# A pass over 27 chunks with the steps of all five engines in a new order: an early-fusion network with a mixture of experts on Trainium2

## Chip, cores and metric

One core of one Trainium2 chip. The metric is the device time of one execution in microseconds (us), the median of several runs. The core has TensorE (PE, with its weight loads as PEld), VectorE (DVE), ScalarE (ACT), GpSimd (POOL) and SyncE (SP, which here only issues transfers). Each engine works through its own list of instructions in order; between engines only semaphores count.

## The reference, cut to what matters

An image of 16 x 128 x 60 x 108 is turned into tokens by a 7 x 7 convolution of stride 3, text tokens are added (16 x 848 tokens of 128 features), a recurrent mixer of four layers follows, and last a mixture of experts. The change lies in the last part:

```python
shared = silu(xt @ sw1) * (xt @ sw3) @ sw2
scores = xt @ gate_w.T
_, idx = top_k(scores + biases, 2)
topv, _ = top_k(scores, 2)
p = sigmoid(topv); p = p / sum(p)
h = silu(einsum('td,edh->eth', xt, w1)) * einsum('td,edh->eth', xt, w3)
y = einsum('eth,ehd->etd', h, w2)
out = einsum('te,etd->td', comb, y) + shared     # comb: p at the chosen experts
h = h + out                                      # xt is layernorm(h)
```

There are 13568 tokens, 8 experts of width 256, and one shared expert.

## The kernel before, in words

Four stages follow one another: the convolution (to about 590 us of the span), the mixer (to about 1872), the **chunk pass** (`moe_front`, about 1883 to 2289) and the tiles (`moe_tiles`, to the end). The chunk pass is what the change touches.

**Chunks, groups, batches.** The 106 blocks of 128 tokens are taken in 27 chunks of 4 blocks (the last has 2); two chunks are a group (14 groups, NGRP); groups 0 to 6 are the first batch, 7 to 13 the second (GRP_CUT is 0, 7, 14). For each chunk q the pass normalises the tokens, stores the normalised rows to HBM, computes the shared expert and stores its sum with the tokens (base rows). For each group b it computes gate scores, picks two experts per token, weighs them and ranks the tokens by their pair of experts. When a batch is ranked, each token gets its slot; the rows are then loaded again block by block (`load_moved`, SP) and scattered by slot (`sort_moved`, an indirect DMA issued by GpSimd). The 56 blocks of the first batch are scattered during the chunk pass, those of the second during the tiles, which read the sorted rows.

**The steps of a chunk**, in the order of the data:
- TensorE `rows_of` (L1358, 4 transposes), VectorE `statistics` (L1155 to L1162), GpSimd root (L1049, a power of -0.5), VectorE `shifted` (L1166), ScalarE `normed` (L1106, four activations that read `root` and `shift` and write `xnrow`), SP store of xn_rows (L1024).
- TensorE `features` (L1367, transposes back), ScalarE `features` (L1095, L1098: xnT and n_hi), VectorE `features_lo` (L1177).
- TensorE `up` in two halves, each six matmuls of 512 columns (L1321 to L1323, through the helper `three`), ScalarE `gated` (L1083, silu), VectorE `product` (L1150), ScalarE `hidden_hi` (L1089), VectorE `hidden_lo` (L1172), TensorE `down` (twelve matmuls into `acc`), ScalarE `summed` (L1079), TensorE `rows_back` (L1329, L1330, again into `acc`), ScalarE `base` (L1073), SP store of base rows (L1033).

**The steps of a group**: TensorE `scores` (L1377), VectorE `choose` (L1188 to L1220), ScalarE `sigmoids` (L1115), TensorE `ranks` (L1386, L1388), VectorE `place` (L1257 to L1260) and `weigh` (L1230 to L1248), GpSimd copies of the token ids (L1056). `place` reads the onehot that `choose` writes and the bank that `ranks` and `scores` share. At the end of a batch VectorE does `slots` (L1267 to L1284), TensorE `table` (L1396) and VectorE `tabulate` (L1290, L1291).

**What sets the order.** Every engine has a loop `for i in ITER` (i from -2 to 32), one chunk per turn, in which each step is written at a fixed distance from i. So TensorE's turn is `up(i)`, `ranks`, `rows_back(i-2)`, `rows_of(i+2)`, `features(i+1)`, `down(i-1)`, `scores`; ScalarE's `gated(i)` twice, `base(i-2)`, `hidden_hi(i)` twice, `features(i+1)`, `summed(i-1)`, `normed(i+2)`, `sigmoids`; VectorE's is

```python
if b is not None: place(b)          # b = group_at(i, 3), each second turn
product(i, 0), product(i, 1)
choose(group_at(i, 2)); weigh(b)
statistics(i + 2)
hidden_lo(i, 0), hidden_lo(i, 1)
features_lo(i + 1)
shifted(i + 2)
```

GpSimd does root(i+2), the ids of a group, then the scatters of `sorted_at(i)`. `sorted_at` gives four blocks for each i from 18 to 31. SP issues the loads of `sorted_at(i+1)`, the store of xn_rows(i+2), and the base rows of group (i-4)/2. A load waits for the scatter of eight blocks earlier, a scatter for its load.

Of the kernel before, what the change touches and what calls it, by code (L numbers as in the profile page):

```python
# [15 lines left out]
I32 = mybir.dt.int32  # L16
U32 = mybir.dt.uint32
ALU = mybir.AluOpType
# [4 lines left out]
NB, D = 16, 128  # L23
# [835 lines left out]
def moe_front(nc, sems, mem, spent, s_filled, tok, p, stage, s_stage, rows_by_token, rows_by_slot, wcat, shared, ident, slot, pair_tab,  # L859
# [112 lines left out]
    def blocks(q):  # L972
        return min(CB, BLK - CB * q)
# [7 lines left out]
    def group_chunks(b):  # L981
        return range(2 * b, min(2 * b + 2, NCHUNK))
# [7 lines left out]
    def has(q):  # L990
        return 0 <= q < NCHUNK

    def group_at(i, lag):

        return (i - lag) // 2 if (i - lag) % 2 == 0 and 0 <= (i - lag) // 2 < NGRP else None
# [12 lines left out]
    with nc.Block() as block:  # L1008
        @block.sync
        def _(sp):  # L1010
            sp.wait_ge(s_filled, 16 * BATCHES)
            for i in ITER:
                for j in sorted_at(i + 1):
                    if j == 0:
                        for s, n in zip(s_xn_out, stored(2 * GRP_CUT[1], 3)):
                            sp.wait_ge(s, n)
                        for s, n in zip(s_base_out, stored(2 * GRP_CUT[1], 4)):
                            sp.wait_ge(s, n)
                    load_moved(sp, j)
                if has(i + 2):  # L1020
                    q = i + 2
                    n = blocks(q)
                    sp.wait_ge(s_xnrow, q + 1)
                    sp.dma_start(rows_by_token[CB * q:CB * q + n, :, 0:D].rearrange("g t d -> t g d"), xnrow[q % 3][:, 0:n, :]  # L1024
                                 ).then_inc(s_xn_out[q % 3], 16)
                b = group_at(i, 4)
                if b is not None:
                    sp.wait_ge(s_base, chunks_until(b))
                    sp.wait_ge(s_id, chunks_until(b))
                    sp.wait_ge(s_p, b + 1)  # L1030
                    for q in group_chunks(b):
                        n = blocks(q)
                        sp.dma_start(rows_by_token[CB * q:CB * q + n, :, D:ROW].rearrange("g t d -> t g d"),  # L1033
                                     brow[q % 4][:, 0:n, :]).then_inc(s_base_out[q % 4], 16)
            for s, n in zip(s_xn_out, stored(NCHUNK, 3)):
                sp.wait_ge(s, n)
            for s, n in zip(s_base_out, stored(NCHUNK, 4)):
                sp.wait_ge(s, n)

        @block.gpsimd  # L1040
        def _(pool):
            for k in range(4):
                nc.gpsimd.memset(brow[k][:], 0.0).then_inc(s_pad, 1)
            pool.wait_ge(s_pad, 4)
            for i in ITER:
                if has(i + 2):
                    q = i + 2
                    pool.wait_ge(s_var, q + 1)
                    nc.gpsimd.tensor_tensor(root[q % 2][:], var[q % 2][:], minus_half[:], ALU.pow).then_inc(s_root, 1)  # L1049
                b = group_at(i, 2)  # L1050
                if b is not None:
                    for q in group_chunks(b):
                        n = blocks(q)
                        if q >= 4:
                            pool.wait_ge(s_base_out[q % 4], 16 * (q // 4))
                        nc.gpsimd.tensor_copy(brow[q % 4][:, 0:n, R_ID - D].bitcast(I32), ids[:, CB * q:CB * q + n]  # L1056
                                              ).then_inc(s_id, 1)
                for j in sorted_at(i):
                    if j == 0:
                        pool.wait_ge(s_slot, 1)  # L1060
                    sort_moved(pool, j)

        @block.scalar
        def _(act):
            op = nc.scalar.activation

            def base(q):
                act.wait_ge(s_rowps, q + 1)
                act.wait_ge(s_pad, 4)
                if q >= 4:  # L1070
                    act.wait_ge(s_base_out[q % 4], 16 * (q // 4))
                n = blocks(q)
                op(brow[q % 4][:, 0:n, 0:D], acc[:, 0:n * D].rearrange("t (g d) -> t g d", d=D), ACT.Copy).then_inc(s_base, 1)  # L1073

            def summed(q):
                act.wait_ge(s_acc, q + 1)
                if q:
                    act.wait_ge(s_rowps, q)
                op(total[:, 0:blocks(q) * D], acc[:, 0:blocks(q) * D], ACT.Copy).then_inc(s_total, 1)  # L1079

            def gated(q, h):
                act.wait_ge(s_up, HALVES * q + h + 1)
                op(silu[h][:, 0:blocks(q) * D], gate_ps[h][:, 0:blocks(q) * D], ACT.Silu).then_inc(s_silu, 1)  # L1083

            def hidden_hi(q, h):
                act.wait_ge(s_prod, HALVES * q + h + 1)
                if q:
                    act.wait_ge(s_acc, q)
                op(h_hi[h][:, 0:blocks(q) * D], prod[h][:, 0:blocks(q) * D], ACT.Copy).then_inc(s_hhi, 1)  # L1089

            def features(q):
                act.wait_ge(s_t2, q + 1)
                if q >= 3:
                    act.wait_ge(s_gate, (q - 3) // NCH + 1)
                op(xnT[q % 3][:, 0:blocks(q) * D], n_ps[:, 0:blocks(q) * D], ACT.Copy).then_inc(s_xnT, 1)  # L1095
                if q >= 2:
                    act.wait_ge(s_up, HALVES * (q - 1))
                op(n_hi[q % 2][:, 0:blocks(q) * D], n_ps[:, 0:blocks(q) * D], ACT.Copy).then_inc(s_nhi, 1)  # L1098
# [16 lines left out]
                op(silu_s[:, 0:n], top_r[:, 0:n, 0:2], ACT.Silu)  # L1115
                op(tanh_s[:, 0:n], top_r[:, 0:n, 0:2], ACT.Tanh, scale=0.5).then_inc(s_prob, 1)

            for i in ITER:
                if has(i):
                    for h in range(HALVES):  # L1120
                        gated(i, h)
                if has(i - 2):
                    base(i - 2)
                if has(i):
                    for h in range(HALVES):
                        hidden_hi(i, h)
                if has(i + 1):
                    features(i + 1)
                if has(i - 1):
                    summed(i - 1)  # L1130
                if has(i + 2):
                    normed(i + 2)
                if group_at(i, 2) is not None:
                    sigmoids(group_at(i, 2))

        @block.vector
        def _(dve):
# [8 lines left out]

            def product(q, h):
                dve.wait_ge(s_silu, HALVES * q + h + 1)
                w = blocks(q) * D
                tt(prod[h][:, 0:w], lin_ps[h][:, 0:w], silu[h][:, 0:w], ALU.mult).then_inc(s_prod, 1)  # L1150

# [138 lines left out]
                nc.vector.tensor_copy(pair_tab[:, k, 0, :], score_ps[0:1, 0:D])  # L1290
                ts(pair_tab[:, k, 1, :], score_ps[0:1, D:2 * D], 1.0, None, ALU.add).then_inc(s_tab, 1)  # L1291

            for i in ITER:
                b = group_at(i, 3)
                if b is not None:
                    place(b)
                    if b + 1 in GRP_CUT:
                        slots(GRP_CUT.index(b + 1) - 1)
                if has(i):
                    for h in range(HALVES):  # L1300
                        product(i, h)
                if group_at(i, 2) is not None:
                    choose(group_at(i, 2))
                if b is not None:
                    weigh(b)
                if has(i + 2):
                    statistics(i + 2)
                if has(i):
                    for h in range(HALVES):
                        hidden_lo(i, h)  # L1310
                if has(i + 1):
                    features_lo(i + 1)
                if has(i + 2):
                    shifted(i + 2)
                if b is not None and b + 1 in GRP_CUT:
                    tabulate(GRP_CUT.index(b + 1) - 1)

        @block.tensor
        def _(pe):
# [76 lines left out]
                    mm = nc.tensor.matmul(score_ps[0:1, e * D:(e + 1) * D], tile_e[:, e:e + 1], ident[:], start=True, stop=True)  # L1396
                mm.then_inc(s_tabps, 1)

            tabled = 0
            for i in ITER:  # L1400
                if has(i):
                    for h in range(HALVES):
                        up(i, h)
                if group_at(i, 3) is not None:
                    ranks(group_at(i, 3))
                if has(i - 2):
                    rows_back(i - 2)
                if has(i + 2):
                    rows_of(i + 2)
                if has(i + 1):  # L1410
                    features(i + 1)
                if has(i - 1):
                    down(i - 1)
                b = group_at(i, 3)
                if b is not None and b + 1 in GRP_CUT:
                    tabled += 1
                    table(tabled - 1)
                b = group_at(i, 1)
                if b is not None:
                    if tabled:  # L1420
                        pe.wait_ge(s_tab, tabled)
                    scores(b)


def moe_tiles(nc, sems, mem, out, rows_by_slot, wcat, ident, pair_tab, s_slot, s_sorted, load_moved, sort_moved):
# [247 lines left out]
```

## Time and profile before

| | |
|---|---|
| median of 3 runs | 2790.51 us (2790.4 to 2794.33) |
| the profiled execution | 2796.9 us |
| its span in the profile | 2795.0 us |
| busy over the span | PE 2522.4 (90%), PEld 1975.0, DVE 2064.1 (74%), ACT 1564.2 (56%), POOL 814.6 us |
| mean granted TensorE clock | 0.944 of full speed |

The span is the time between the first and the last instruction of one execution; the execution's own time is 1.9 us longer. Shares of busy time are means over four unlike stages. The granted clock is given as a share of 2.4 GHz; TensorE runs at that or at half of it, and a number between is a mean over a stretch. A row of a timeline gives the start and the duration; neighbouring instructions on an engine overlap, so what an instruction costs its engine is read from start to start. The bracket at the end is the idle time ahead of it and what ended that.

### The profile page before, as it was taken

The numbers are of one execution on the slowest core, as the hardware profiler recorded it, in microseconds if no ns is written. First come the engines' busy times: TensorE is split into PE (matmuls) and PEld (weight loads), VectorE is DVE, ScalarE is ACT, GpSimd is POOL, SyncE is SP. The second block draws the span as 40 slices with busy tenths as digits, with TensorE's granted clock in tenths as the row PEclk, the third lists the DMA queues.
The fourth block names the chain that finished last, engine by engine and source line by source line (L and its number), as shares of the span: only waits on it lengthen the run. The fifth ranks groups of instructions, "written<-read, shape, count | busy, mean of one in ns | idle before, by whom it ended". The sixth has DMA issues, their size and how long they took to land. (4 is left out here: it accounts for less than half of the span.)

```text
span 2795.0 us, 41095 instructions
## 1 busy us (share of the span) xinstructions
PE 2522.4 (90%) x12776; PEld 1975.0 (71%) x12776; DVE 2064.1 (74%) x5770; ACT 1564.2 (56%) x3270; POOL 814.6 (29%) x1298
## 2 busy tenths in 40 slices
PE   7999999959999998999999899976776759999997
PEld 7999999936656565656656565655665648888886
DVE  8877777647778787877788787865565657777776
ACT  4333333347777777777777777754443425555553
POOL 2211111122232424232232324221111356633332
PEclk9999999969999999999999999997887879999999
DMA  4333333275000000000000000000111464522220
GB/s 150 103 101 100 98 100 101 75 234 169 1 1 1 1 1 1 1 1 1 1 1 1 1 1 1 1 5 27 43 31 52 118 187 135 151 71 58 62 65 25
DMA packets 122145, 158.97 MB, mean 57 GB/s; under 512 B 14700, under 2 KB 96772, under 8 KB 121040
## 3 DMA queue, kind: packets, MB, share of 16 engines
q1 hardware_dynamic: 111728, 135.25, 17.1%
q0 software_dynamic: 10208, 21.10, 2.2%
q8 instruction: 110, 1.80, 0.3%
q14 instruction: 99, 0.81, 0.1%
HBM read 99.81 MB, written 60.01 MB: 57 GB/s over the span
## 5 line engine op out<-in xcount | busy, mean ns | idle before, releaser
L290 PE MATMUL conv<-x_hi,w_hi 128*128 128x360 f32 (+1 forms) x1120 | 361.9, 323 | 18.6 <-DVE x_lo L238 18.6
L292 PE MATMUL conv<-x_hi,w_lo 128*128 128x360 f32 (+1 forms) x1120 | 362.3, 324 | 0.0
L291 PE MATMUL conv<-x_lo,w_hi 128*128 128x360 f32 (+1 forms) x1120 | 361.7, 323 | 0.0
L563 POOL TENSOR_SCALAR rs_shift<-mv 106x4 f32<-106x4 f32 x192 | 67.6, 352 | 827.7 <-DVE mv L707 826.1
L644 ACT ACTIVATE rows<-ps,rs_shift,rs_r 106x128 f32<-106x128 f32 x768 | 289.4, 466 | 31.6 <-POOL rs_shift L569 31.6
L719 DVE SCALAR_TENSOR_TENSOR u<-m,dw,u 128x424 f32<-128x424 f32 x384 | 252.3, 657 | 54.2 <-ACT u L669 46.8
L577 PE MATMUL ps<-xx_hi,w_hi 128*128 128x424 f32 x512 | 261.7, 511 | 4.9 <-ACT keep L681 1.8
L1494 ACT ACTIVATE tile_silu<-tile_up 128x256 f32<-128x256 f32 x320 | 123.1, 385 | 235.8 <-PE tile_up L1570 235.8
L613 PE MATMUL ps<-u,kh_w 128*128 128x424 f32 x512 | 235.5, 564 | 15.0 <-ACT u L659 14.6
L1482 POOL DMA_INDIRECT out<-tile_out,tile_rows x160 | 157.6, 985 | 267.5 <-DVE tile_out L1534 246.0
L290 PEld LDWEIGHTS conv<-x_hi,w_hi 128*128 128x128 f32 x1120 | 211.9, 189 | 18.6 <-issue 18.6
L629 PE MATMUL ps<-hid,w 128*128 128x424 f32 x512 | 219.9, 522 | 1.7 <-ACT hid L681 1.7
L566 POOL TENSOR_TENSOR rs_r<-rs_v,minus_half 106x4 f32<-106x4 f32 x192 | 210.4, 1096 | 16.0
L149 POOL TENSOR_SCALAR x_sums<-x_stage 128x20 f32<-128x20 f32 x144 | 86.2, 598 | 435.6 <-DVE x_lo L241 241.0
L1515 DVE SCALAR_TENSOR_TENSOR tile_hid<-tile_silu,tile_rows,tile_up 128x256 f32<-128x256 f32 x320 | 153.9, 481 | 79.4 <-ACT tile_silu L1494 73.6
L291 PEld LDWEIGHTS conv<-x_lo,w_hi 128*128 128x128 f32 x1120 | 211.5, 189 | 0.0
L292 PEld LDWEIGHTS conv<-x_hi,w_lo 128*128 128x128 f32 x1120 | 211.0, 188 | 0.0
L703 DVE BATCH_NORM_STATS2 stats<-ps 106x6 f32<-106x128 f32 x768 | 170.2, 285 | 53.6 <-PE ps L594 53.6
L174 ACT ACTIVATE x_hi<-x_stage 128x360 fp32r<-128x360 f32 x96 | 48.5, 505 | 238.6 <-PE conv L292 216.7
L578 PE MATMUL ps<-xx_lo,w_hi 128*128 128x424 f32 x512 | 182.0, 355 | 0.0
L579 PE MATMUL ps<-xx_hi,w_lo 128*128 128x424 f32 x512 | 181.3, 354 | 0.0
L681 ACT ACTIVATE hid<-ps,b1f 128x424 f32<-128x424 f32 x256 | 156.0, 622 | 41.5 <-PE ps L579 40.7
(228 smaller groups left out, 6488.1 us busy)
## 6 DMA issues: line engine op xcount, KB each, us to landing
x_stage<-in_x SPq DMA_DIRECT2D x144, 360.0 KB, 3.0
tile_rows<-rows_by_slot SPq DMA_DIRECT2D x160, 130.0 KB, 2.1
e<-rows_by_token SPq DMA_DIRECT2D x106, 130.0 KB, 2.4
rows_by_slot<-pad_row SPq DMA_DIRECT2D x1, 10790.0 KB, 45.3
rows_by_slot<-pad_row SPq DMA_DIRECT2D x1, 10010.0 KB, 74.9
rows_by_token<-base_rows SPq DMA_DIRECT2D x26, 264.0 KB, 3.8
rows_by_token<-xn_rows SPq DMA_DIRECT2D x26, 256.0 KB, 2.6
e<-in_e SPq DMA_DIRECT2D x3, 1152.0 KB, 8.8
```

Of the source, the lines that this page charges most:

```text
L290: nc.tensor.matmul(out, w_hi[:, j, w, :], v_hi, start=first, stop=False)
L291: nc.tensor.matmul(out, w_hi[:, j, w, :], v_lo, start=False, stop=False)
L292: mm = nc.tensor.matmul(out, w_lo[:, j, w, :], v_hi, start=False, stop=last)
L566: nc.gpsimd.tensor_tensor(w.r[:], w.v[:], nhalf[:], ALU.pow).then_inc(w.root, 1)
L577: nc.tensor.matmul(out, w_hi, hi, start=True, stop=False)
L578: nc.tensor.matmul(out, w_hi, lo, start=False, stop=False)
L579: return nc.tensor.matmul(out, w_lo, hi, start=False, stop=stop)
L613: nc.tensor.matmul(to, kh_w[:, i, cols], w.u[:], start=True, stop=True).then_inc(w.kh, 1)
L629: nc.tensor.matmul(side, w2[:, i, j, :], w.hid[j], start=(j == 0), stop=(j == HT - 1)).then_inc(w.down, 1)
L644: ins = op(w.rows[:, g, :], w.side[0:G, g * D:(g + 1) * D], ACT.Identity, bias=w.shift[:, g:g + 1], scale=w.r[:, g:g + 1])
L703: ins = nc.vector.bn_stats(w.stats[:, g, :], w.side[0:G, g * D:(g + 1) * D])
L719: stt(out=w.u[:], in0=w.m[:, j:j + CH], scalar=dw[:, i, j:j + 1], in1=w.u[:], op0=ALU.mult, op1=ALU.add).then_inc(w.dw, 1)
```

## The change

The loops over single chunks go; each engine gets a loop over bodies g of two chunks, in which every step stands at its own place and distance. No step is added or taken away, and none changes in itself, but `product`, which gets one more wait. In numbers of a body: TensorE does `up` half 0 of chunk 2g-2 before, and half 1 after, `rows_back`, `rows_of` and `features`; VectorE takes up products of chunks 2g-3 and 2g-2, `choose`, `place` and `weigh` of group g-2 all in one body. On GpSimd the root of chunk q now stands right ahead of the scatters of `sorted_at(q)`, where it was the root of q+2. SP issues base rows one turn earlier. `tabulate` of a batch moves to the head of the next group's `choose`, `table` to ahead of its `scores`, with the wait for `tabulate` behind it.

```diff
@@ SP
-                b = group_at(i, 4)
+                b = group_at(i, 3)
@@ GpSimd (rooted, numbered, sort_some: the old steps as functions)
+            for g in range(NGRP + 3):
+                group(g - 2, numbered)
+                chunk(2 * g, rooted)
+                sort_some(2 * g)
+                chunk(2 * g + 1, rooted)
+                sort_some(2 * g + 1)
@@ ScalarE
+            for g in range(NGRP + 2):
+                chunk(2 * g - 1, features)
+                chunk(2 * g - 2, gated, 1)
+                chunk(2 * g - 3, summed)
+                chunk(2 * g, normed)
+                chunk(2 * g - 1, gated, 0)
+                chunk(2 * g - 2, hidden_hi, 0)
+                chunk(2 * g - 2, hidden_hi, 1)
+                chunk(2 * g, features)
+                chunk(2 * g - 1, gated, 1)
+                chunk(2 * g - 3, base)
+                group(g - 1, sigmoids)
+                chunk(2 * g - 2, summed)
+                chunk(2 * g - 1, hidden_hi, 0)
+                chunk(2 * g + 1, normed)
+                chunk(2 * g, gated, 0)
+                chunk(2 * g - 1, hidden_hi, 1)
+                chunk(2 * g - 2, base)
@@ VectorE
             def product(q, h):
                 dve.wait_ge(s_silu, HALVES * q + h + 1)
+                if q:
+                    dve.wait_ge(s_hlo, HALVES * (q - 1) + h + 1)
...
+            def placed(b):
+                place(b)
+                if b + 1 in GRP_CUT:
+                    slots(GRP_CUT.index(b + 1) - 1)
+
+            def chosen(b):
+                if b in GRP_CUT[1:]:
+                    tabulate(GRP_CUT.index(b) - 1)
+                choose(b)
+
+            for g in range(NGRP + 2):
+                group(g - 2, chosen)
+                chunk(2 * g - 4, hidden_lo, 0)
+                chunk(2 * g - 4, hidden_lo, 1)
+                chunk(2 * g - 1, statistics)
+                chunk(2 * g - 3, product, 0)
+                chunk(2 * g - 2, features_lo)
+                chunk(2 * g - 3, product, 1)
+                chunk(2 * g - 1, shifted)
+                group(g - 2, placed)
+                chunk(2 * g - 3, hidden_lo, 0)
+                group(g - 2, weigh)
+                chunk(2 * g, statistics)
+                chunk(2 * g - 3, hidden_lo, 1)
+                chunk(2 * g - 2, product, 0)
+                chunk(2 * g - 1, features_lo)
+                chunk(2 * g - 2, product, 1)
+                chunk(2 * g, shifted)
+            tabulate(BATCHES - 1)
@@ TensorE
+            def scored(b):
+                if b in GRP_CUT[1:]:
+                    k = GRP_CUT.index(b) - 1
+                    table(k)
+                    pe.wait_ge(s_tab, k + 1)
+                scores(b)
+
+            for g in range(NGRP + 3):
+                chunk(2 * g - 3, up, 1)
+                chunk(2 * g - 1, rows_of)
+                chunk(2 * g - 2, features)
+                chunk(2 * g - 5, rows_back)
+                group(g - 2, ranks)
+                chunk(2 * g - 4, down)
+                chunk(2 * g - 2, up, 0)
+                chunk(2 * g - 4, rows_back)
+                chunk(2 * g, rows_of)
+                chunk(2 * g - 1, features)
+                chunk(2 * g - 2, up, 1)
+                group(g - 1, scored)
+                chunk(2 * g - 3, down)
+                chunk(2 * g - 1, up, 0)
+            table(BATCHES - 1)
```

`chunk(q, step, ...)` does the step if 0 <= q < 27, `group(b, step)` if 0 <= b < 14. The removed lines are the loops over i, told above.

## Rows read from the trace of the kernel before

**Rows 1.** Windows: stretch, its length, busy PE, PEld, DVE, ACT, POOL, clock, DMA, GB/s
```profile
1993.50:2021.10 27.60, 20.08 (x109) 17.16 (x109) 16.86 (x98) 11.98 (x27) 3.02 (x4) 0.88 0.14 40
```

**Rows 2.** Waits over 1900 to 2270 us: total us, times, longest
```profile
PE up L1321 <- DVE mn_lo L1177: 90.4, 25, 5.3
DVE pair_ranked L1257 <- PE scores_ps L1388: 72.3, 12, 6.8
...
DVE prod L1150 <- ACT silu L1083: 62.3, 28, 7.1
```

**Rows 3.** Timeline of VectorE, two iterations: start us, duration us, engine, line, what
```profile
2001.18 0.21 DVE L1188 TENSOR_TENSOR biased<-scores_ps,gate_b 128x64 f32<-128x64 f32 x1
...
2006.06 0.89 DVE L1155 BATCH_NORM_STATS2 stats<-tok_rows_ps 128x6 f32<-128x128 f32 x4
...
2014.75 0.39 DVE L1257 TENSOR_TENSOR pair_ranked<-scores_ps,pair_count 128x224 f32<-128x224 f32 x1 [5.32 <-PE scores_ps L1388]
...
2017.33 0.17 DVE L1230 TENSOR_SCALAR score_sig_near<-score_tanh 128x16 f32<-128x16 f32 x1
...
2019.56 0.89 DVE L1155 BATCH_NORM_STATS2 stats<-tok_rows_ps 128x6 f32<-128x128 f32 x4
...
2020.97 1.29 DVE L1172 TENSOR_TENSOR h_lo<-prod,h_hi 128x512 fp32r<-128x512 f32 x2
2022.18 0.68 DVE L1177 TENSOR_TENSOR mn_lo<-xn_ps,mn_hi 128x512 fp32r<-128x512 f32 x1
```

**Rows 4.** Timeline of TensorE, steps at full clock; last, scores at the lower clock
```profile
1911.74 0.50 PE L1321 MATMUL up<-mn_hi,s_hi 128*128 128x512 f32 x1 [1.31 <-DVE mn_lo L1177]
...
1914.61 0.39 PE L1329 MATMUL shared_acc<-mident,total 128*128 128x128 f32 x2
...
1991.20 1.85 PE L1377 MATMUL scores_ps<-gate_w,mxn 128*128 128x8 f32 x16
...
1999.74 0.38 PE L1329 MATMUL shared_acc<-mident,total 128*128 128x128 f32 x2
...
2001.53 0.60 PE L1358 MATMUL tok_rows_ps<-mident,tok 128*128 128x128 f32 x4
...
2002.47 0.47 PE L1321 MATMUL shared_acc<-h_hi,s_hi 128*128 128x512 f32 x1
...
2013.76 0.96 PE L1388 MATMUL scores_ps<-pair_onehot,prefix 128*128 128x224 f32 x8
...
2116.14 3.58 PE L1377 MATMUL scores_ps<-gate_w,mxn 128*128 128x8 f32 x16 [6.34 <-DVE tile_experts L1291]
```

**Rows 5.** Timeline, roots of chunks 3, 16, 17, 18, 20, 26; the last scatter
```profile
1909.11 1.01 POOL L1049 TENSOR_TENSOR mroot<-mvar,m_minus_half 128x4 f32<-128x4 f32 x1 [7.65 <-DVE mvar L1162]
...
1909.51 1.29 DVE L1172 TENSOR_TENSOR h_lo<-prod,h_hi 128x512 fp32r<-128x512 f32 x2 [0.48 <-ACT h_hi L1089]
...
2092.38 1.38 POOL L1049 TENSOR_TENSOR mroot<-mvar,m_minus_half 128x4 f32<-128x4 f32 x1 [12.76 <-DVE mvar L1162]
...
2113.91 1.38 POOL L1049 TENSOR_TENSOR mroot<-mvar,m_minus_half 128x4 f32<-128x4 f32 x1 [19.88 <-DVE mvar L1162]
...
2132.78 1.38 POOL L1049 TENSOR_TENSOR mroot<-mvar,m_minus_half 128x4 f32<-128x4 f32 x1 [17.49 <-DVE mvar L1162]
...
2160.95 1.38 POOL L1049 TENSOR_TENSOR mroot<-mvar,m_minus_half 128x4 f32<-128x4 f32 x1 [12.74 <-DVE mvar L1162]
...
2244.34 1.41 POOL L1049 TENSOR_TENSOR mroot<-mvar,m_minus_half 128x4 f32<-128x4 f32 x1 [6.82 <-DVE mvar L1162]
...
2287.73 0.96 POOL L848 DMA_INDIRECT rows_by_slot<-e,slot  x1 [0.30 <-issue]
```

**Rows 6.** SP's queue at chunk 20; loads of the sort (L843), issue to landing
```profile
2164.31 0.37 SPq L1024 DMA_DIRECT2D rows_by_token<-xn_rows  x1
2164.79 1.04 SPq L1033 DMA_DIRECT2D rows_by_token<-base_rows  x2
...
DMA to landing us min/median/max: 2.0/3.3/3.9
```

More of the change, by code:

```diff
@@ L991, in has, with chunk, group @@
         return 0 <= q < NCHUNK
+    def chunk(q, step, *more):
+        if has(q):
+            step(q, *more)
+    def group(b, step):
+        if 0 <= b < NGRP:
+            step(b)
     def group_at(i, lag):
@@ L1044, in _, with rooted, numbered, sort_some @@
             pool.wait_ge(s_pad, 4)
[L1045 to L1057, printed above, removed]
+            def rooted(q):
+                pool.wait_ge(s_var, q + 1)
+                nc.gpsimd.tensor_tensor(root[q % 2][:], var[q % 2][:], minus_half[:], ALU.pow).then_inc(s_root, 1)
+            def numbered(b):
+                for q in group_chunks(b):
+                    n = blocks(q)
+                    if q >= 4:
+                        pool.wait_ge(s_base_out[q % 4], 16 * (q // 4))
+                    nc.gpsimd.tensor_copy(brow[q % 4][:, 0:n, R_ID - D].bitcast(I32), ids[:, CB * q:CB * q + n]
+                                          ).then_inc(s_id, 1)
+            def sort_some(i):
                 for j in sorted_at(i):
@@ L1116, in sigmoids @@
                 op(tanh_s[:, 0:n], top_r[:, 0:n, 0:2], ACT.Tanh, scale=0.5).then_inc(s_prob, 1)
[L1118 to L1134, printed above, removed]
+            for g in range(NGRP + 2):
[16 more added lines that the diff above has]
+                chunk(2 * g - 2, base)
         @block.vector
@@ L1291, in tabulate @@
                 ts(pair_tab[:, k, 1, :], score_ps[0:1, D:2 * D], 1.0, None, ALU.add).then_inc(s_tab, 1)
[L1293 to L1316, printed above, removed]
+            def placed(b):
[25 more added lines that the diff above has]
+            tabulate(BATCHES - 1)
         @block.tensor
@@ L1397, in table @@
                 mm.then_inc(s_tabps, 1)
[L1399 to L1422, printed above, removed]
+            def scored(b):
[20 more added lines that the diff above has]
+            table(BATCHES - 1)
 def moe_tiles(nc, sems, mem, out, rows_by_slot, wcat, ident, pair_tab, s_slot, s_sorted, load_moved, sort_moved):
```

## The prediction, made before the changed kernel ran

> **What bounds the kernel now.** I read the profile in the order windows, waits, timelines. The chunk pass is about 400 us of the 2795 us span, and in it no engine is full: in two of its chunks, 27.6 us, TensorE is busy 20.1 us at a granted clock of 0.88, VectorE 16.9, ScalarE 12.0, GpSimd 3.0 [rows 1]. So the pass is held by a chain, and the waits say which: over the pass VectorE sat idle 72.3 us until the ranks matmuls were done and 62.3 us until ScalarE's silu was [rows 2]. In the old order one iteration is one chunk: `up` needs `features_lo`, VectorE's next to last step; `product` needs `up` and silu, and is VectorE's first big step. So TensorE waits for VectorE and then VectorE for TensorE, once per chunk. In every second iteration `place`, at the head of VectorE's list, waits for `ranks` instead, queued behind the whole `up`: 5.32 us in [rows 3]. In sum 134.6 us of VectorE's 370 us in the window of [rows 2].
>
> **VectorE's work in a body.** From [rows 3], start of a step to start of the next: `choose` 4.88 (2001.18 to 2006.06), `place` with two products 2.58, `weigh` 2.23, `statistics` 1.41, two `hidden_lo` 1.21. A product has the shape of a `hidden_lo`, and so has `features_lo`: two products 1.21, `place` 1.37, `features_lo` 0.60; for `shifted` I put 0.1. A body of two chunks: 4.88 + 1.37 + 2.42 + 2.23 + 2.82 + 2.42 + 1.20 + 0.2 = 17.5 us. That nothing was forgotten shows in [rows 2]: 370 - 134.6 = 235 us over 13.4 bodies is 17.6.
>
> **TensorE's work in a body**, at the full clock, from [rows 4]: twelve `up` matmuls took 2.87 (1911.74 to 1914.61), so 24 take 5.7; the 12 of `down`, the same shape and pace, 2.8; `rows_back` 1.79 twice; `rows_of` with `features` 0.94 twice; `scores` 1.85; `ranks` 0.96 and its first matmul, 1.1. Sum 17.0 us. So the floor is VectorE's 17.5 us, with TensorE only 0.5 under it.
>
> **Does the new order reach it?** I laid the four lists beside each other, VectorE's body beginning at 0. `hidden_lo` of chunk 2g-4 ends at 6.1 and frees `down`, TensorE 6.2 to 7.7; `features_lo` ends at 8.7, TensorE then does `up` half 0 to 10.3, `rows_back`, `rows_of`, `features`, `up` half 1 to 14.5, `scores` to 16.4, `down` to 17.8, `up` of the next chunk to 19.2 and so on round to 24.2, where the next `hidden_lo` ended at 23.6. What VectorE wants has been ready before: ranks (needed 9.4, done at about 6), silu (needed 15.6, ready 11.6; needed 25.0, ready 20.5), n_hi (needed 16.2, ready 14.2), scores (needed 17.5, ready 16.4). The shortest margin is the root: var at 7.5, pow 1.4, wanted at 9.3. The new wait in `product`, on `hidden_lo` of the chunk before, is on VectorE's own earlier instruction with at least one other step between: nothing. ScalarE has 13 us of work in 17.5. GpSimd's list costs nothing here. I take 17.9 us per body: the floor plus 0.4 for refills; bounds 17.5 (no waits at all) and 21 (TensorE's present 20.1 us at its present mixed clock, plus its remaining waits).
>
> **The first 18 chunks**, told by the roots on GpSimd, one per chunk [rows 5]. Up to the root of chunk 3 (1909.11) the start-up chain is the same: no change (bounds -3 and +3). From there to chunk 17 are seven bodies. Before: to 2113.91, with some 7.5 us for `slots` of the first batch (21.5 us between the roots of 16 and 17; the other 13 intervals average 14.1). After: 7 x 17.9 + 7.5 + 4.1, the last for the table: TensorE now waits ahead of `scores` of group 7 for `tabulate`, which stands at the head of VectorE's `chosen`, and VectorE then waits for those scores, 3.58 us at the lower clock [rows 4]. 137 us against 204.8: -67.9. Then chunk 17 to 18: 7.6 us against 18.9, as the old order had its table stall there: -11.3. Root of chunk 18 at about 2053.6.
>
> **Chunks 18 to 26, beside the sort: here the change takes something back.** GpSimd's list was root(i+2), four scatters of set i; it is root(q), scatters of set q, root(q+1). SP's list still issues the loads of set q only after the store of xn_rows(q), and that needs root(q). The scatters used to have two chunks of lead; now there is a loop through two queues. One turn: from a root's start to SP's store 3.36 (2160.95 in [rows 5] to 2164.31 in [rows 6]), less 0.37 for a root of 1.01, since VectorE then stands at `shifted` and does nothing else, and less some 0.2 for the steps VectorE now has between: 2.8. Store to next issue 0.48, the first load 3.3 to landing [rows 6], four scatters at 1.26 [rows 5] 5.0, a handover 0.1: 11.7 us. For an odd chunk SP also issues two stores of base rows (1.04) ahead of the loads [rows 6], and GpSimd has two copies, for which I put 0.5: 13.2. Mean 12.5 (rounded up), so 8 turns take 100 us where VectorE alone would give 8 x 8.95 = 72, and where before took 111.6: -11.6. By the landing's ends, 2.0 and 3.9, the stretch is 90 to 105. TensorE does its 20 us of mixed-clock work inside 25 and does not decide.
>
> The roots come in two lengths, 1.01 and 1.38 us. The one at 1909.11 began while VectorE was idle until 1909.51 and took 1.01; the ordinary ones, which begin as VectorE goes on to `hidden_lo`, took 1.38 [rows 5]; `hidden_lo` reads two SBUF tensors. The Trainium skill, SBUF — State Buffer, section SBUF: two separate sides, says that GpSimd and VectorE hold one pair of ports as an exclusive lock and that a VectorE operation with two SBUF inputs keeps out a GpSimd operation that reads SBUF. By that rule a fuller VectorE would push GpSimd's steps back, which speaks against this change; were each root of the sort loop 1.38, the sum would be 3 us longer. The trace agrees as to the two lengths.
>
> **The tail.** Before, the last root (2244.34) was followed by 32 scatters up to 2288.7: 44.4 us. Nothing else ends later; the next stage starts from there. After, 24 are left: first start 6.1 us after the root, 24 x 1.265 = 30.4, and about 2 for SP, which must store a late group's base rows ahead of a set of loads: 38.5, -5.9 (bounds 36.5 and 44.4).
>
> **Sum** -67.9 - 11.3 - 11.6 - 5.9 = -96.7. The profiled execution took 2796.9 us (span 2795.0 and 1.9 around it), which gives 2700; the median of the runs is 6.4 below that execution, so I say 2694. The tile stage keeps its instructions: nothing.
>
> **Rivals.**
> - *TensorE decides in the first part* (15%). It has 0.5 us to spare per body. If its clock stays at 0.82 to 0.88, a body is 21 us: 7 x 3.1 = +22, 2716. For it: today its gaps are followed by slow stretches. Against it: after the change its longest gap in a body is about 1 us, where the longest at `up` was 5.3 [rows 2]. The Trainium skill, TensorE: Matmul & The Clock Gate, section What's actually happening, says that the slow state is the default and that activity releases it; by it a body with short gaps should run at the full clock, and the sum stands.
> - *The sort loop doesn't gate* (10%): root and scatters overlap in a way I don't see. 8 x 8.95: 28 less, 2666.
> - *Transfers are slower in the loop* (9%), as loads now come right behind 520 KB of stores. Landing 2 us later: +16, 2710.
> - *Slower than before* (3%). TensorE never leaves the lower clock. The scores at 3.58 against 1.85 us show a factor of 1.9 [rows 4]; 17.0 us become about 31. Seven bodies and 11.6 are 229 (+24), chunk 17 to 18 -5, the sort chunks 8 x 15.5 = 124 (+12), the tail as before: 2821. It decides once a body exceeds the present 28.2 us (197.3 over seven), TensorE being 1.66 times slower than at full clock throughout. Against it: even today's clock is 0.88 with 7.6 us of idling.
> - *No effect* (3%): a cross-engine order I misread still closes the loop per chunk, and a body stays at 28.2: 2790.
>
> **Chances.** The forecast has 60%, its own range 2681 to 2712. The range over the cases: down to the sort loop not gating, 2664, up past the TensorE case, 2726; only the last two rivals and the ends of the others lie outside. 0.2%, 5.6 us, is about what a measurement of this kernel can tell from no change: faster 95%, the same 2%, slower 3% (the no-effect case is split between faster and same).
>
> **What would show it.** In the profile after: roots 17.5 to 18.5 us apart per two chunks up to chunk 17; VectorE's waits for silu and ranks nearly gone; TensorE's clock above 0.95 there. From chunk 18, roots 11.5 to 13.5 apart, and a wait of GpSimd's scatters for the loads, absent today; VectorE's `shifted` waiting for the root. The last root near 2154, the last scatter near 2192. Wrong would be: roots still 14 apart (order misread), 9 apart beside the sort (no loop), or idle time at `up` with a clock of 0.85.

## The result, and the profile after

The changed kernel takes 2700.66 us (median of 4 runs, 2697.77 to 2705.15), the kernel before 2790.56: a ratio of 0.9676, 95% interval 0.9659 to 0.9693. The profiled execution took 2701.88 us with a span of 2700.1. The forecast was 2694, in a range of 2664 to 2726.

**Bodies before the sort.** Windows of the changed kernel, two bodies in mid pass and one beside the sort; columns as in [rows 1]:

```profile
1930.80:1948.70 17.90, 17.16 (x113) 15.13 (x112) 17.06 (x99) 11.80 (x26) 2.65 (x4) 1.00 0.22 61
1970.00:1988.00 18.00, 17.23 (x116) 15.30 (x115) 17.09 (x101) 12.23 (x27) 2.65 (x4) 1.00 0.25 70
2054.00:2079.50 25.50, 21.75 (x101) 18.65 (x101) 14.72 (x83) 10.69 (x26) 10.41 (x12) 0.73 0.39 114
```

A body now takes 17.46 us (below) where it took 28.2. TensorE is busy 17.2 us in windows of 17.9 and 18.0 us, which is 16.7 us to a body; it was busy 20.1 us in 27.6 [rows 1], 20.5 to a body, with the same matmuls: its granted clock went from 0.88 to 1.00. In the last row, beside the sort, a body is longer than the window of 25.5 us, VectorE is busy 14.7 us in it and the clock is down to 0.73.

The waits over the chunks before the sort (1900 to 2040 us):

```profile
POOL mroot L1055 <- DVE mvar L1180: 125.0, 15, 13.7
...
PE scores_ps L1400 <- DVE tile_experts L1309: 6.1, 1, 6.1
...
PE up L1344 <- DVE mn_lo L1195: 3.7, 5, 0.8
DVE biased L1206 <- PE scores_ps L1400: 3.7, 1, 3.7
```

Both waits of VectorE in [rows 2], for ranks and for silu, are gone. What is left is above all one wait of 3.7 us for the scores of group 7, once. TensorE's wait at `up` comes to 3.7 us; before, from 1900 us up to the root of chunk 17 as here, it was 55.0. Over the whole pass (1900 to 2250 us) VectorE waits 0.4 us for ranks and never for silu, and TensorE 6.1 us at `up`, against 90.4 in [rows 2].

**One body on VectorE**, timeline:

```profile
1939.13 0.17 DVE L1180 TENSOR_SCALAR mvar<-mean_var 128x4 f32<-128x4 f32 x1
1939.21 0.69 DVE L1168 TENSOR_TENSOR prod<-up,silu 128x512 f32<-128x512 f32 x1
1939.82 0.68 DVE L1195 TENSOR_TENSOR mn_lo<-xn_ps,mn_hi 128x512 fp32r<-128x512 f32 x1
1940.41 0.68 DVE L1168 TENSOR_TENSOR prod<-up,silu 128x512 f32<-128x512 f32 x1
1941.01 0.15 DVE L1184 SCALAR_TENSOR_TENSOR mshift<-mean_var,mroot 128x4 f32<-128x4 f32 x1
1941.08 0.38 DVE L1275 TENSOR_TENSOR pair_ranked<-scores_ps,pair_count 128x224 f32<-128x224 f32 x1
...
1942.44 0.69 DVE L1190 TENSOR_TENSOR h_lo<-prod,h_hi 128x512 fp32r<-128x512 f32 x1
1943.05 0.17 DVE L1248 TENSOR_SCALAR score_sig_near<-score_tanh 128x16 f32<-128x16 f32 x1
```

Product 0.61, `features_lo` 0.59, product 0.60, `shifted` 0.07, `place` 1.36, `hidden_lo` 0.61: start to start, with no bracket of idle time anywhere.

**The roots** (L1055 now), one per chunk: chunks 3, 15, 16, 17, 18, 19, 26, then the last scatter of the first batch:

```profile
1904.46 1.01 POOL L1055 TENSOR_TENSOR mroot<-mvar,m_minus_half 128x4 f32<-128x4 f32 x1 [8.83 <-DVE mvar L1180]
...
2009.19 1.01 POOL L1055 TENSOR_TENSOR mroot<-mvar,m_minus_half 128x4 f32<-128x4 f32 x1 [8.59 <-DVE mvar L1180]
...
2024.16 1.38 POOL L1055 TENSOR_TENSOR mroot<-mvar,m_minus_half 128x4 f32<-128x4 f32 x1 [13.69 <-DVE mvar L1180]
...
2039.24 1.01 POOL L1055 TENSOR_TENSOR mroot<-mvar,m_minus_half 128x4 f32<-128x4 f32 x1 [13.71 <-DVE mvar L1180]
...
2046.86 1.38 POOL L1055 TENSOR_TENSOR mroot<-mvar,m_minus_half 128x4 f32<-128x4 f32 x1 [6.34 <-DVE mvar L1180]
...
2061.96 1.05 POOL L1055 TENSOR_TENSOR mroot<-mvar,m_minus_half 128x4 f32<-128x4 f32 x1
...
2154.50 1.04 POOL L1055 TENSOR_TENSOR mroot<-mvar,m_minus_half 128x4 f32<-128x4 f32 x1
...
2193.78 0.96 POOL L848 DMA_INDIRECT rows_by_slot<-e,slot  x1 [0.31 <-issue]
```

Six bodies from chunk 3 to 15 take 104.7 us, 17.46 each. Against [rows 5]:

| stretch | before | forecast | after |
|---|---|---|---|
| root of chunk 0 to 3 | 23.4 | 23.4 | 21.9 |
| 3 to 17 | 204.8 | 136.9 | 134.8 |
| 17 to 18 | 18.9 | 7.6 | 7.6 |
| 18 to 26, beside the sort | 111.6 | 100 | 107.6 |
| 26 to the end of the last scatter | 44.3 | 38.5 | 40.2 |
| sum | 403.0 | 306.4 | 312.2 |

The pass is 90.8 us shorter. The span is 94.9 shorter, as this execution also came 3.2 us earlier to the pass (first root at 1882.5, before 1885.7), and the stage behind it takes 0.9 us less. The code ahead of the pass is the same; over all profiled executions here the first root lies between 1877.4 and 1886.1, so a span can hold up to 9 us in which the pass has no part. The stretches are measured from root to root for that reason.

**The loop beside the sort**, timeline of one turn (chunk 19), GpSimd, VectorE, ScalarE and SP:

```profile
2061.96 1.05 POOL L1055 TENSOR_TENSOR mroot<-mvar,m_minus_half 128x4 f32<-128x4 f32 x1
2063.04 0.16 DVE L1184 SCALAR_TENSOR_TENSOR mshift<-mean_var,mroot 128x4 f32<-128x4 f32 x1 [4.51 <-POOL mroot L1055]
2063.24 1.50 ACT L1121 ACTIVATE xn_rows<-tok_rows_ps,mshift,mroot 128x128 f32<-128x128 f32 x4 [4.47 <-DVE mshift L1184]
2064.77 0.37 SPq L1032 DMA_DIRECT2D rows_by_token<-xn_rows  x1
2065.25 1.05 SPq L1041 DMA_DIRECT2D rows_by_token<-base_rows  x2
2066.34 2.03 SPq L843 DMA_DIRECT2D e<-rows_by_token  x3
2070.65 1.04 POOL L848 DMA_INDIRECT rows_by_slot<-e,slot  x1 [7.64 <-DMA e<-rows_by_token]
...
2074.53 0.96 POOL L848 DMA_INDIRECT rows_by_slot<-e,slot  x1 [0.30 <-issue]
2075.49 0.33 POOL L1062 COPY base_rows<-token_ids 128x4 int32<-128x4 int32 x2
2075.77 1.04 POOL L1055 TENSOR_TENSOR mroot<-mvar,m_minus_half 128x4 f32<-128x4 f32 x1
```

VectorE stood 4.51 us at `shifted`, ScalarE then does `normed`, SP stores 2.81 us after the root began, issues base rows and, at 2066.34, the loads; the first load is 4.3 us on its way, and four scatters later the next root begins, 13.8 us after the one before. In the first turn, chunk 18, the root at 2046.86 is taken up later by VectorE and ScalarE, and SP's store follows 4.99 us after the root began:

```profile
2049.08 0.15 DVE L1184 SCALAR_TENSOR_TENSOR mshift<-mean_var,mroot 128x4 f32<-128x4 f32 x1
...
2051.85 0.36 SPq L1032 DMA_DIRECT2D rows_by_token<-xn_rows  x1
```

The waits of 2040 to 2200 us say the same:

```profile
POOL rows_by_slot L848 <- DMA e<-rows_by_token: 65.9, 11, 8.7
DVE mshift L1184 <- POOL mroot L1055: 36.1, 8, 6.9
```

GpSimd's scatters never waited for loads beside the sort before (roots 18 to 26); now they do, 65.9 us in 11 waits, the last three of them, 7.5 us, in the tail.

### The profile page after: what moved, and what is told of

Same layout as the page of the kernel before. It is cut to its first block and busy times, and to the rows that moved or that the text cites. A ratio compares the mean times of both kernels' runs of the same rounds, so it can differ in the third digit from the quotient of the medians.

```text
span 2700.1 us, 41147 instructions
## 1 busy us (share of the span) xinstructions
PE 2486.2 (92%) x12776; PEld 1952.1 (72%) x12776; DVE 2059.2 (76%) x5770; ACT 1557.9 (58%) x3270; POOL 809.3 (30%) x1298
```

## The experiments

A time with a ratio is the median of four or five executions, the ratio to the kernel before. The other experiments were executed once and are read by their stretches. Each of those stretches varies too: the eight turns from root 18 to 26, 107.6 us in the changed kernel, take 104.1 to 106.5 in e3, e4 and e6, which leave the sort loop as it is.

**e1_loads_ahead**, SP only:

```diff
-                for j in sorted_at(i + 1):
+                for j in sorted_at(i + 2):
```

> The changed kernel, with SP issuing the loads of each scatter set one turn earlier (ahead of the store of xn_rows(q), not behind it). Nothing else differs; GpSimd's list stays root(q), scatters of q, root(q+1). Theory (a loop root, xn_rows, loads, scatters, next root holds chunks 18 to 26): the loop is cut, roots of chunks 18 to 26 span 70 to 80 us instead of 107.6, GpSimd's wait for the loads and VectorE's wait at shifted vanish; the tail stays at 40; the time falls by 28 to 37 us, to about 2667. Rival (the stretch is slow because of traffic, GpSimd's own scatter work or TensorE's low clock there): all that stays, so the time stays within 6 us of 2700.

2661.17 us, ratio 0.9523 (0.9496 to 0.9550). Roots of chunks 18 to 26 span 70.0 us, tail 36.1. The two roots, then the waits of this kernel over the sort stretch:

```profile
2041.87 1.38 POOL L1055 TENSOR_TENSOR mroot<-mvar,m_minus_half 128x4 f32<-128x4 f32 x1 [6.32 <-DVE mvar L1180]
...
2111.85 1.41 POOL L1055 TENSOR_TENSOR mroot<-mvar,m_minus_half 128x4 f32<-128x4 f32 x1 [0.87 <-DVE mvar L1180]
```

```profile
POOL rows_by_slot L848 <- DMA e<-rows_by_token: 9.4, 4, 3.8
...
PE up L1344 <- DVE mn_lo L1195: 3.2, 4, 1.1
```

VectorE waits for no other engine in that list any more; the same traffic, the same scatters and the same roots take 37.6 us less. The rival, that traffic, scatter work or TensorE's low clock slows the stretch, has fallen: the loop was the cost. The granted clock rose with its end, from 0.87 over the eight turns of the changed kernel to 1.00 here, so the low clock came of the loop. The tail, expected at 40, is 36.1: the first scatter comes 3.5 us behind the last root, in the changed kernel 5.3, and none of the later ones waits for a load; the time fell by 39.5 us, 2.5 more than the top of the range given.

**e7_scatters_behind**, GpSimd only:

```diff
-                sort_some(2 * g)
+                sort_some(2 * g - 2)
...
-                sort_some(2 * g + 1)
+                sort_some(2 * g - 1)
```

> The changed kernel with GpSimd's old distance alone: behind the root of chunk q stand the scatters of set q-2, as before the change; SP as changed. Theory: this too cuts the loop (a root needs no load of its own chunk), sort stretch 70 to 80 us, but 32 scatters are left for the tail, 43 to 45 us instead of 40: 2669 to 2673, 3 to 5 above e1. Rival (traffic or scatter work): 2700 plus the longer tail, 2705.

2674.18 us, ratio 0.9570 (0.9542 to 0.9597); sort stretch 70.0, tail 44.9. The loop can be cut at its other end as well, and to the same length; what differs is the eight more scatters behind the last root. It lies 13 us above e1 rather than 3 to 5. From the first root to the first tile load it takes 285.8 us where e1 takes 275.7: 8.8 of the 10.1 are the tail, since e1's was 4 shorter than expected, and the other 3 us of the medians are not in the pass.

**e2_ahead_five**, e1 and one line more:

```diff
-    SORT_PER = -(-BLK_CUT[1] // (NCHUNK + 6 - SORT_FROM))
+    SORT_PER = 5
```

> As e1_loads_ahead, and five blocks to a set instead of four (12 sets). Theory: with the loop cut, GpSimd has 8.7 us per chunk for a root and 6.3 us of scatters, so the sort stretch stays at 70 to 80 us, and only 16 scatters instead of 24 are left behind the last root; the stage then ends with the last base rows, some 31 us behind the last root, instead of 40: 2656. Rival (the tail is set by VectorE's work of the last groups and not by scatters, or five scatters fill GpSimd): no better than e1.

2657.82 us, ratio 0.9507 (0.9479 to 0.9535). Sort stretch 73.0; last scatter 26.6 us after the last root, but the next stage starts 32.0 after it, since SP's last base rows go out late. Its queue in this kernel, with the first tile load of the next stage behind it:

```profile
2151.43 0.36 SPq L1041 DMA_DIRECT2D rows_by_token<-base_rows  x1
2154.21 0.33 SPq L1491 DMA_DIRECT2D tile_rows<-rows_by_slot  x1
```

SP waited 8.7 us for `weigh` ahead of those base rows, and VectorE had nothing but `place`, `slots` and `weigh` from 2141.3 on. So the end has passed from the scatters to VectorE's work on the last group, as expected. From e1's root of chunk 18 to its first tile load it is 111.3 us, here 104.9. The medians differ by only 3.3 us and their runs overlap.

**e8_base_rows_late**, SP's own part of the change undone:

```diff
-                b = group_at(i, 3)
+                b = group_at(i, 4)
```

> The changed kernel with SP's own part undone: base rows of a group stored one turn later again. In the sort stretch the 1.04 us of these two issues then stand ahead of the loads of even chunks instead of odd ones. Theory: the loop has the same length over two turns, so roots 18 to 26 span 104 to 110 us; the last base rows go out one turn later on SP, and the tail may grow by 0 to 5: 2700 to 2706. Rival (the earlier base rows carry part of the gain, through the ring of four base-row buffers): VectorE or ScalarE waits for stored base rows and bodies before chunk 18 grow beyond 17.5, 2710 or more.

2708.44 us, ratio 0.9686 (0.9657 to 0.9715), 2 us above the range given. Bodies stay at 17.47 and no wait for the four buffers appears: the rival is out. The stretch 18 to 26 takes 110.7; its first turn is 19.3 us (15.1 with the change), as SP waits once, before the first loads, for base rows just stored, and the other seven take 91.3 against 92.5. The experiment also says something of the loads. Here base rows stand ahead of the loads of even chunks, and from the issue of its loads to its first scatter chunk 20, 22 or 24 takes 5.2, 4.6 and 4.8 us, the odd ones 2.8 to 4.1 (and chunk 18, which had waited for those rows to land, 3.0); in the changed kernel the odd chunks have the base rows and take 3.8 to 4.9 us (mean 4.4), the even ones 2.9 to 4.5 (mean 3.9). SP's waits in this kernel over that stretch:

```profile
SPq L1032 <- ACT xn_rows L1121: 83.2, 9, 10.4
SPq L1026 <- DMA rows_by_token<-base_rows: 4.6, 1, 4.6
```

**e10_five_in_loop**, the changed kernel with `SORT_PER = 5` alone, one execution:

> The changed kernel with five blocks to a set, loads not moved: one scatter more per turn. In e2 the same edit, without the loop, moved the sort stretch from 70.0 to 73.0. Theory (here each scatter lies on the loop): 8 turns longer by 1.27 us plus up to 0.4 for one more load to issue, 107.6 becomes 118 to 121; 16 scatters instead of 24 are left, the tail goes from 40 to 30 to 33; the time stays near 2700. Rival (the turn is set by the first load's landing or by VectorE, and scatters overlap it): 107 to 111.

The stretch takes 114.3 us, 6.7 more than with four; tail 27.4; 2701.5 us. More than the rival's 107 to 111, less than my 118 to 121. The expectation was added to 107.6, the longest of the four stretches on record with four blocks; the fifth scatter itself counts nearly in full. From the first scatter of a turn to the next root the eight turns take 50.4 us, with four blocks 40.5: 1.23 us a turn. What is shorter here has no part in the scatters: the ways of the first loads are 31.2 us in sum against 33.1, and SP issued its last two stores of base rows in the loop in 1.05 us, where it took 2.3 in the changed kernel. Over the pass it costs nothing: from the first root to the first tile load 313.0 us, with four blocks 317.4, as the tail is 12.8 shorter.

**e3_more_vector**, one execution. It adds work on scratch data and leaves nothing out:

```diff
+    idle_out = [sb(f"idle_out{k}", [D, CH]) for k in range(2)]
...
+                for k in range(2):
+                    tt(idle_out[k][:], flat_tok[:, 0:CH], flat_tok[:, CH:2 * CH], ALU.mult)
                 choose(b)
```

> The changed kernel with two more products of 128 x 512 (into scratch) at the head of each choose, 14 times: 1.2 us more VectorE work per body. Theory (VectorE's work is the floor of a body in chunks 3 to 17): a body goes from 17.46 to 18.6 to 18.7 us, all of it; in the sort stretch, where VectorE waits for the root anyway, nothing. Rival (a chain through TensorE or ScalarE sets the 17.46, VectorE has slack): 17.5 to 17.9.

Body 18.65 us, +1.19 for 1.2 us of work; the sort stretch 106.5, among the 104.1 to 107.6 of the same loop. VectorE is the floor before the sort and not beside it.

**e4_more_tensor**, one execution; ahead of the matmuls of `up`, behind its waits:

```diff
+                if h == 0 and q % 2 == 0:
+                    for _ in range(16):
+                        nc.tensor.matmul(gate_ps[0][:, 0:D], ident[:], ident[:], is_transpose=True, start=True, stop=True)
```

> The changed kernel with 16 more transposes of 128 columns ahead of the first up of each even chunk: 1.7 us more TensorE work per body at the full clock. Theory (VectorE at 17.46 is the floor, TensorE at 17.0 right below): TensorE now has 18.7 and decides, a body of 18.5 to 19.0 us. If TensorE's real need were lower than my sum, as its rows overlap, the body would grow by less than 1.0. Rival (the floor is a latency chain with TensorE far below it): the body grows by nothing or, as the added work lies on the chain, by the full 1.7.

Body 18.35 us, +0.89, a little under the 18.5 given. Windows and waits of this kernel:

```profile
1970.00:1988.40 18.40, 18.40 (x128) 16.53 (x128) 16.76 (x98) 11.80 (x26) 2.66 (x4) 1.00 0.22 60
```

```profile
DVE stats L1173 <- PE tok_rows_ps L1384: 3.2, 4, 0.8
```

TensorE is now busy in the whole body and VectorE waits for it at `statistics`, 0.8 us a time. With 1.7 us added and 0.9 showing, TensorE had 0.8 us to spare per body; my sum had 0.5.

**e6_two_prods**, one execution: two buffers for each half of `prod`, no wait in `product`:

```diff
-                if q:
-                    dve.wait_ge(s_hlo, HALVES * (q - 1) + h + 1)
-                tt(prod[h][:, 0:w], ...
+                tt(prods[q % 2][h][:, 0:w], ...
...
```

> The changed kernel with the new wait of product gone: prod has two buffers per half, by the parity of the chunk, so it needs no wait for hidden_lo. Theory (the wait costs nothing, VectorE's own earlier instruction is long done): a body stays at 17.46 within 0.1. Rival (a semaphore wait on VectorE costs about 0.1 to 0.2 us each, four per body): 16.9 to 17.1.

Body 17.46. The added wait costs nothing. (2697.6 us in a single execution, against 2697.8 to 2705.2 for the changed kernel.)

**e5_old_order_busy**, one execution, on the kernel before:

```diff
                     scores(b)
+                if 0 <= i < NCHUNK - 1:
+                    pe.wait_ge(s_prod, HALVES * (i + 1))
+                    for _ in range(14 if i % 2 else 40):
+                        nc.tensor.matmul(gate_ps[0][:, 0:D], ident[:], ident[:], is_transpose=True, start=True, stop=True)
```

> The kernel before the change, with idle TensorE time filled: behind down and scores of each chunk 40 (even chunks) or 14 (odd) extra transposes into a free bank, so that TensorE stays busy until the next up. Nothing else is moved. It asks how much of the gain is only the clock. Rival (the gain is mostly TensorE's clock, 0.82 to 0.88 before and 1.00 after): two chunks fall from 28.2 to 22 us or less. Theory (the gain is the order; the clock helps only as up starts faster): 1.0 to 1.3 us less per chunk, so two chunks at 25.5 to 26.5.

Window of this kernel, the stretch of [rows 1], and its waits:

```profile
1993.50:2021.10 27.60, 25.09 (x174) 22.29 (x173) 18.20 (x101) 13.52 (x32) 4.23 (x7) 1.00 0.14 40
```

```profile
DVE pair_ranked L1257 <- PE scores_ps L1388: 11.9, 3, 4.0
...
DVE prod L1150 <- ACT silu L1083: 9.0, 6, 2.3
```

With the clock at 1.00 the old order takes 24.79 us for two chunks against 28.19: 3.4 less, somewhat more than the 1.7 to 2.7 expected, and far from 22. VectorE's two waits stand as before, only shorter (11.9 and 9.0 us in 70, against 18.6 and 12.4 before the filling). So of the 10.7 us that a body gains, 3.4, about a third, came with the clock alone, and the other 7.3 only with the order. The filling may hold TensorE up a little itself, which would make the clock's share somewhat larger; that was not tried. The kernel took 2756.5 us.

**e9_table_early**, e2 with `tabulate` moved:

```diff
-            def chosen(b):
-                if b in GRP_CUT[1:]:
-                    tabulate(GRP_CUT.index(b) - 1)
-                choose(b)
+            def weighed(b):
+                weigh(b)
+                if b + 1 in GRP_CUT[1:-1]:
+                    tabulate(GRP_CUT.index(b + 1) - 1)
...
-                group(g - 2, chosen)
+                group(g - 2, choose)
...
-                group(g - 2, weigh)
+                group(g - 2, weighed)
```

> As e2_ahead_five, and tabulate of the first batch stands right behind weigh of group 6 instead of at the head of choose of group 7. TensorE's table has been done by then, so scores of group 7 can run while VectorE goes on with its body. Theory (the 5.1 us that the roots of chunks 16 and 17 lie farther apart than usual are VectorE's 3.7 us wait for those scores and tabulate itself): 15.1 becomes 10.5 to 12.5 us, the time falls by 3 to 4 us against e2, to about 2654. Rival (TensorE's lower clock behind its 3.8 us wait for tile_expert is what costs): the interval stays above 14.

2652.33 us (5 runs, 2644.82 to 2656.1), ratio 0.9500 (0.9484 to 0.9516). Roots of 16 and 17 are 10.8 us apart (15.1), at the near end of the expected; VectorE's wait for the scores is gone. TensorE's waits of this kernel:

```profile
PE scores_ps L1419 <- DVE tile_expert L1302: 3.8, 1, 3.8
...
PE scores_ps L1400 <- DVE tile_experts L1309: 2.2, 1, 2.2
```

TensorE still waits 3.8 us for `tile_expert`, and its granted clock is 0.50 behind that wait (2015 to 2022 us), but the interval shrank all the same, so the rival is out. From the first root to the first tile load it takes 265.1 us, e2 269.8: 4.7 less, of which 3.9 lie between the roots of 3 and 17. The median is 48 us below that of the changed kernel; against e2's it is 5.5, but the runs of the two overlap.

## Why the prediction was right, and where it was off

- **What bounds the kernel.** Right: the chain `features_lo`, `up`, silu, `product`, once per chunk. Its waits (134.6 us of VectorE in [rows 2]) are gone, and e5 shows that they are not TensorE's clock in disguise.
- **VectorE's 17.5 us as the floor, 17.9 taken.** The body is 17.46, the floor itself; the 0.4 us for refills was not there. In e3 a body grows by just the work that is added to VectorE. The check of the floor against the waits came out by luck: it took 13.4 bodies of 27.6 us, where a body is 28.2, and left the 7.5 us of `slots` in. Put right it is 228 us over 13.1 bodies, 17.4.
- **TensorE at 17.0.** Near: e4 finds 16.7, as the windows do. (`down` is six matmuls per chunk and 12 per body, as the sum has it, and not the twelve per chunk of the list of steps.) The rival in which TensorE decides had its margin right (under 1 us) and its clock wrong: in the bodies before the sort, with no wait at `up` longer than 0.8 us, the granted clock was 1.00. The Trainium skill (TensorE: Matmul & The Clock Gate, What's actually happening) has activity release the slow state. The trace agrees: 0.88 in the window of before and 1.00 after.
- **The wait in `product`** costs nothing: e6.
- **Chunks 3 to 17**: 134.8 for 136.9: 3.1 less from the seven bodies, 1.0 more from the table stall (5.1 for 4.1: a wait of 3.7 us, `tabulate`, and what moved behind it).
- **The sort loop** was there, in the order told, and this was the step that was mis-sized: 107.6 for 100. Two terms of it above all. The first load's way, taken at 3.3 us with 0.1 for the handover, was 4.1 in the mean of eight turns (2.9 to 4.9), 5.9 us in all; the rows of before had these loads issued two chunks ahead of any need, and I took their median although in the loop they go out right behind the stores. Most of the excess, 4.1 us, lies in the four turns whose loads also stand behind two stores of base rows (mean 4.4), and when e8 moved those stores to the even chunks the slow loads moved with them. Why a load is slower there stays open. The second is the first turn: from root to SP's store 5.0 instead of 2.8, since VectorE is not yet waiting at `shifted` then but has four steps ahead of it, and ScalarE has `summed` ahead of `normed`: 2.2 us. Together 8.1. Another 1.4 went between SP's stores and loads, nearly all at chunk 25, where the two stores of base rows took 2.3 us to issue instead of 1.05. Against that, the way from the first scatter to the next root was 1.5 shorter than summed, and 0.4 had been rounded up: 7.6. e1 and e7 show that the loop is the cause of the stretch's length and what it costs, 37.6 us: more than the 28 of the rival without a loop, as the loop was longer and VectorE alone needs 70.0, not 72. Other executions of this loop took 104.1 to 106.5, so 1 to 3.5 of the 7.6 us may be no more than the spread between executions.
- **The tail**: 40.2 for 38.5, in two waits for loads behind the first scatter (0.9 and 2.3 us) and two scatters of 1.5 and 2.3 us instead of 0.96, less the first scatter, which came 0.8 us sooner than the 6.1 taken.
- **The start-up**, put at nothing, gave 1.5 us.
- **The shared ports.** I let a root be 1.01 us where VectorE is idle. So it is in the loop (1.04), and more: see the last section.
- **The end**: the forecast of 2694 is 6.7 us low, and that is not the 5.8 by which the pass's sum was too low. The profiled execution came to 2701.9 for a sum of 2700.2 by luck, as 4.1 us outside the pass (3.2 ahead of it, 0.9 behind) happened to be saved. And the median lies only 1.2 us below that execution, where I took over 6.4 from the kernel before.

Fallen rivals: no effect, slower, the sort loop not gating, TensorE deciding. The transfers' rival was right in part: a first load took 0.7 us longer in the mean, where it had 2.

## What to carry to other kernels

Where two engines hand one item to and fro, the period is the sum of their steps and handovers; laid out at the right distances it falls to the fullest engine's work, which can be summed beforehand from starts in the trace and was met here within 0.1 us. When steps are moved in one queue, follow every pair of queues that talk through another (here GpSimd's scatters and SP's loads): a lead of two chunks was lost, unseen in any list by itself, and one index in SP's loop was worth 40 us. The clock of a stretch followed its gaps here: closing them took it from 0.88 to 1.00, and the clock alone, in e5, gave about a third of what a body gained.

## What the runs showed of the hardware that was not expected

The roots on GpSimd alternate between 1.01 and 1.38 us from chunk 3 to 18 of the changed kernel, by what VectorE does beside them; in the sort loop, where VectorE mostly stands idle, all take 1.04 or 1.05. Timeline of the changed kernel, chunks 5 and 6:

```profile
1921.93 1.01 POOL L1055 TENSOR_TENSOR mroot<-mvar,m_minus_half 128x4 f32<-128x4 f32 x1 [8.59 <-DVE mvar L1180]
...
1921.76 0.69 DVE L1168 TENSOR_TENSOR prod<-up,silu 128x512 f32<-128x512 f32 x1
...
1929.41 1.38 POOL L1055 TENSOR_TENSOR mroot<-mvar,m_minus_half 128x4 f32<-128x4 f32 x1 [6.21 <-DVE mvar L1180]
...
1929.24 0.69 DVE L1190 TENSOR_TENSOR h_lo<-prod,h_hi 128x512 fp32r<-128x512 f32 x1
```

The root at 1921.93 runs beside a product, which reads one operand from PSUM, and takes 1.01; the one at 1929.41 runs beside `hidden_lo`, which reads two SBUF tensors, and takes 1.38. In the traces of the two kernels, before and changed, every root that begins some 0.2 us into a `hidden_lo` takes 1.38 to 1.42 us and every other one 1.01 to 1.05. The Trainium skill, SBUF — State Buffer, SBUF: two separate sides, tells of an exclusive lock on a pair of ports against just such operations, held by whichever begins first. For a root that comes second the trace agrees, with 0.37 us per root. For one that comes first it does not: at 1909.11 the root began 0.40 us ahead of two `hidden_lo`, and these took 1.29 us in all [rows 5], as two of them do with no root beside them (at 2054.03 in the changed kernel).

Giving TensorE useless work made the old kernel faster: 2756.5 us in one execution with filling, against 2787.8 to 2801.2 for the kernel before over its runs.
